# Query projection of all batches ahead of the loop, the odd key in column strips, and reordered gated attention in a six-layer kernel

## The chip, the cores and the metric

One core of a Trainium2 chip. The metric is device time in microseconds of one launch. Engines by the profile's names: PE is TensorE (PEld its weight loads), DVE is VectorE, ACT is ScalarE, POOL is GpSimd, SP is SyncE, which here issues most DMAs. PEclk is the share of TensorE's full clock that was granted; its two levels are 1.00 (2.4 GHz) and 0.50 (1.2 GHz).

## The reference

`x` has 8 batches of 64 rows of 256 numbers, all in float32. Six residual layers follow one another: cross attention, gated attention, a mixture of experts with ReLU, cross attention with grouped queries (GQA below), rotary attention, and experts with GELU. Each layer adds its result to x, computed from the normalised rows. The two that the change touches:

```python
# layer 2, gated attention: 16 query heads, 4 key heads, D = 128, 64 causal keys
qg, k, v = split(layernorm(x) @ w_qkv.T)
q, gate = split(qg)
q, k = rope(layernorm_head(q)), rope(layernorm_head(k))
out = softmax(causal(q @ k.T / sqrt(D))) @ v
x = x + (out * sigmoid(gate)) @ w_o.T

# layer 4, GQA: 16 query heads, 4 key heads, D = 128, keys = 1601 of context + 64 of x
q = rope(rms_norm(x_n @ Wq.T), draft_position_ids)
kv = concatenate([context, x_n])               # 1665 rows
k = rope(rms_norm(kv @ Wk.T), positions); v = kv @ Wv.T
x = x + softmax(q @ k.T * D ** -0.5) @ v @ Wo.T
```

## The kernel before

Every layer is a block of its own in which each engine follows an order written out by hand, with semaphores between them; a block ends when all engines are through. An engine runs its own list strictly in order.

**GQA** (`context_gqa`, lines 1002 to 1640, in the profile from 860 to 1942 us) loops over the 8 batches. The first parts of the next batch are written into the end of each pass, so that the loop turns in the middle of the work. One pass has these stages:

- *Key stage.* The work is cut into 18 units (`UNITS`): two of queries (8 heads each, 512 columns) and 16 of keys (4 column ranges `COLS` of some 416 keys times 4 key heads). For each, TensorE projects (`unit`: 32 matmul records of 64 columns at L1392 for a query unit, 4 of 416 at L1402 for a key unit; the profile shows two records for a float32 product) into one of three banks of PSUM. ScalarE squares it (L1282), VectorE rotates it (`rotate`: a product with the cosines at L1571 and two halves with the sines at L1578), GpSimd adds both (L1232) and later multiplies by the reciprocal root (L1242). TensorE sums the squares over the head with a matrix of ones: for queries a full 128x512 product (L1418), for keys four products in strips of 32 columns (L1421). ScalarE takes Ln and Exp of the sums (L1303, L1308) and makes bfloat16 copies (`low_copy`, L1313). SyncE sends the four rows of roots through DRAM to spread them over the partitions (`spread_roots`). Values of some key tiles are projected in between (`values`, L1430).
- *Trials.* 32 bfloat16 products of queries with keys (L1452), each reduced to its maximum by VectorE (L1589); value tiles between them (`VALUES_BY_TRIAL`). Then the peaks are turned and spread (L1486 to L1493).
- *Score stage.* 14 key tiles (`KEYS`), thirteen of 128 keys and the last of one key, for 1665 = 13 x 128 + 1. For each, TensorE makes the scores (`scores`, L1466, two banks), VectorE adds the negative peaks (L1606), ScalarE takes Exp (L1365), TensorE weighs (`weigh`, L1479). Between the tiles VectorE makes the angles of the batch after next (`angle_step`, six steps, L1525 to L1537), and normalises the rows of the next batch, which TensorE turns (L161) and VectorE copies behind the context (L1544).
- *Tail.* VectorE divides by the sums (L1622, L1627), TensorE projects query unit 0 of the next batch, turns the attention rows (L1509), projects query unit 1, and makes the output projection (L1515). VectorE rotates both query units and writes y (L1635, L1638), SyncE stores y (L1201).

Ahead of the loop stand the loads, the norm of batch 0, its angles and tables, and the angles of batch 1.

**Gated attention** (`gated_and_relu`, lines 1663 to 2133, from 602 to 809 us) loops over 4 tiles of 128 rows. Per tile TensorE projects 5 units of raw heads and one of values (`project`, L1904), then 4 units of gates (`project_gates`, L1915), all through the two banks of `proj_ps`. ScalarE copies the raw units (L1807), VectorE takes statistics of each head and normalises (L2017, L2037), TensorE turns (`turn_heads`, L1927), ScalarE scales (L1838), VectorE and GpSimd rotate (`rotate`, L2046, L2052, L1789, L1792). Then scores (L1941), softmax (VectorE L2184 to L2197, GpSimd, ScalarE L2212), `weigh`, the gates (L2069) and the output projection (L1972). The norm of tile t + 2, and the projections, heads and gates of tile t + 1 run inside tile t. The sigmoid needs another table of ScalarE than Ln and Exp do.

## Time and profile before

| what | us |
|---|---|
| median of 3 runs | 2100.24 |
| lowest and highest | 2096.96, 2111.49 |
| the profiled execution | 2100.95 |
| its span | 2099.2 |
| TensorE busy | 1795.8 (86%) |
| mean granted clock of TensorE | 0.925 |

The span runs from the first to the last instruction; some 1.75 us lie around it. Busy time is a sum over a whole span: which engine holds a stage up has to be read from that stage.

### The profile page before, as it was taken

The page shows a single profiled execution, that of the slowest core. Times are in us where ns is not written, and L with a number is a line of the kernel's source. Part 1 is how long each engine was busy: PE and PEld are TensorE (multiplying, and loading weights), DVE is VectorE, ACT ScalarE, POOL GpSimd, SP SyncE. Part 2 cuts the span into 40 slices and gives each one's busy share as a digit, 9 for nine tenths or more (in the row PEclk, how much of TensorE's full clock was granted, in tenths as well). Part 3 has the DMA queues.
Part 4 walks back from the last instruction along what each step waited for, and adds up shares of the span by engine and source line. Part 5 has one row for each costly group of instructions (what it writes and reads, how often), then busy time and mean ns, then how long its engine had stood idle before and what let it go on. Part 6 is the DMA issues. An engine that isn't in the chain of part 4 may idle for free. (4 is left out here: it accounts for less than half of the span.)

```text
span 2099.2 us, 38176 instructions
## 1 busy us (share of the span) xinstructions
PE 1795.8 (86%) x13990; PEld 1204.4 (57%) x13998; DVE 1273.5 (61%) x2463; ACT 899.5 (43%) x1485; POOL 558.9 (27%) x555
## 2 busy tenths in 40 slices
PE   5788787888666877699999999999999999999457
PEld 2455554555435664438567485683855838658244
DVE  6466446555525764586665856648567486574574
ACT  5455653566334432263352633526335263352223
POOL 5033312331213340060421504206033060330110
PEclk9999998999877998699999998989989899898678
DMA  4775377455830003120110101102011020110200
GB/s 133 161 192 131 96 163 184 113 131 129 211 121 15 9 16 144 58 66 32 53 64 20 65 31 57 59 20 65 31 53 64 5 80 31 44 40 0 68 16 26
DMA packets 91561, 157.53 MB, mean 75 GB/s; under 512 B 12185, under 2 KB 82744, under 8 KB 90683
## 3 DMA queue, kind: packets, MB, share of 16 engines
q1 hardware_dynamic: 58074, 103.16, 15.1%
q10 hardware_dynamic: 33376, 52.79, 11.6%
q8 instruction: 82, 1.34, 0.3%
q14 instruction: 29, 0.23, 0.0%
HBM read 132.88 MB, written 23.05 MB: 74 GB/s over the span
## 5 line engine op out<-in xcount | busy, mean ns | idle before, releaser
L1606 DVE TENSOR_TENSOR gqa_work<-gqa_big_ps,gqa_work 128x512 f32<-128x512 f32 x224 | 152.4, 689 | 135.0 <-PE gqa_big_ps L1466 118.8
L1479 PEld LDWEIGHTS gqa_pv_ps<-gqa_v,gqa_work 128*128 128x128 f32 (+1 forms) x1792 | 215.1, 191 | 9.0 <-issue 3.5
L1479 PE MATMUL gqa_pv_ps<-gqa_v,gqa_work 128*128 128x129 f32 (+1 forms) x1792 | 218.0, 275 | 0.0
L1365 ACT ACTIVATE gqa_work<-gqa_work 128x1024 f32<-128x1024 f32 x112 | 118.4, 1057 | 227.3 <-DVE gqa_work L1606 227.3
L1466 PE MATMUL gqa_big_ps<-gqa_q,gqa_k 128*128 128x256 f32 (+1 forms) x896 | 213.0, 381 | 0.0
L1402 PE MATMUL gqa_big_ps<-gqa_weights_ctxT,gated_weights_wqk 128*128 128x416 f32 (+1 forms) x512 | 199.3, 529 | 11.2 <-DVE gqa_by_sin L1578 11.2
L1430 PE MATMUL gqa_pv_ps<-gated_weights_wv,gqa_weights_ctxT 128*128 128x512 f32 x416 | 198.5, 600 | 6.1 <-ACT gqa_v L1296 6.1
L1578 DVE SCALAR_TENSOR_TENSOR gqa_by_sin<-gqa_big_ps,gqa_norm_w,gqa_sin 64x416 f32<-64x416 f32 (+2 forms) x292 | 193.5, 663 | 6.8
L1466 PEld LDWEIGHTS gqa_big_ps<-gqa_q,gqa_k 128*128 128x128 f32 (+1 forms) x896 | 155.2, 183 | 32.1 <-DVE gqa_work L1606 6.9
L1232 POOL TENSOR_TENSOR gqa_q<-gqa_q,gqa_by_sin 128x512 f32<-128x512 f32 x16 | 20.3, 1269 | 575.0 <-DVE gqa_by_sin L1578 575.0
L1589 DVE TENSOR_REDUCE gqa_peaks<-gqa_big_ps 128x1 f32<-128x416 f32 (+1 forms) x256 | 134.1, 583 | 43.3 <-PE gqa_big_ps L1452 43.3
L1402 PEld LDWEIGHTS gqa_big_ps<-gqa_weights_ctxT,gated_weights_wqk 128*128 128x128 f32 x512 | 91.6, 190 | 119.3 <-issue 67.3
L1232 POOL TENSOR_TENSOR gqa_k<-gqa_k,gqa_by_sin 128x416 f32<-128x416 f32 (+1 forms) x128 | 127.2, 993 | 116.3 <-DVE gqa_by_sin L1578 113.7
L1282 ACT ACTIVATE gqa_square<-gqa_big_ps 128x416 f32<-128x416 f32 (+2 forms) x146 | 76.7, 526 | 147.5 <-PE gqa_big_ps L1402 46.4
L1242 POOL TENSOR_TENSOR gqa_k<-gqa_k,gqa_work 128x416 f32<-128x416 f32 (+1 forms) x128 | 134.3, 1070 | 7.9 <-DMA gqa_work<-gqa_rstd_rows 7.9
L499 POOL TENSOR_TENSOR cross_k_square<-cross_k_square 128x448 f32<-128x448 f32 (+1 forms) x32 | 33.1, 1033 | 348.2 <-ACT cross_k_square L560 348.2
L1430 PEld LDWEIGHTS gqa_pv_ps<-gated_weights_wv,gqa_weights_ctxT 128*128 128x128 f32 x416 | 77.5, 191 | 78.4 <-issue 61.0
L1571 DVE SCALAR_TENSOR_TENSOR gqa_k<-gqa_big_ps,gqa_norm_w,gqa_cos 128x416 f32<-128x416 f32 (+1 forms) x128 | 83.4, 651 | 46.1 <-ACT gqa_square L1282 42.3
L623 ACT COPY cross_v<-cross_kv_ps 128x256 f32<-128x256 f32 (+1 forms) x112 | 40.1, 372 | 164.4 <-PE cross_kv_ps L722 124.8
L636 ACT ACTIVATE cross_prob<-cross_big_ps,cross_key_bias 128x1024 f32<-128x1024 f32 (+1 forms) x88 | 96.2, 1109 | 25.9 <-PE cross_big_ps L778 25.0
L778 PE MATMUL cross_big_ps<-cross_q_stack,cross_k_stack 128*128 128x64 bf16 (+2 forms) x1792 | 75.1, 198 | 33.3 <-issue 20.0
L1392 PE MATMUL gqa_big_ps<-gqa_xnT,gated_weights_wqk 128*128 128x64 f32 x576 | 99.7, 355 | 0.5 <-DVE gqa_xnT L147 0.5
(424 smaller groups left out, 3244.3 us busy)
## 6 DMA issues: line engine op xcount, KB each, us to landing
cross_k_stack<-cross_k_spread ACTq DMA_DIRECT2D x32, 672.0 KB, 13.6
gqa_work<-gqa_rstd_rows SPq DMA_DIRECT2D x24, 832.0 KB, 4.9
cross_k_stack<-cross_k_spread ACTq DMA_DIRECT2D x32, 528.8 KB, 9.8
gqa_weights_ctxT<-in_ctxT SPq DMA_DIRECT2D x7, 1601.0 KB, 6.5
cross_k_spread<-cross_k_parts SPq DMA_DIRECT2D x24, 448.0 KB, 6.5
cross_k_spread<-cross_k_parts SPq DMA_DIRECT2D x24, 352.5 KB, 2.7
gqa_pos<-in_pos SPq DMA_DIRECT2D x10, 800.5 KB, 4.2
gqa_work<-gqa_rstd_rows SPq DMA_DIRECT2D x8, 834.0 KB, 4.2
```

The source lines that it names most:

```text
L636: a.activation(prob[0:n, j % 2, :, :], big_ps[0:n, both:both + 2, :].rearrange("p c (g k) -> p (c g) k", g=4), ACT.Exp, bias=bias).then_in ...
L1232: g.tensor_tensor(exact, exact, view(by_sin[:, u % 2, :]), ALU.add).then_inc(summed.sem, 1)
L1242: g.tensor_tensor(exact, exact, view(reciprocal_root(u)), ALU.mult).then_inc(rope_done.sem, 1)
L1365: a.activation(now, now, ACT.Exp).then_inc(prob_done.sem, 1)
L1392: mm = pe.matmul(big_ps[:, u % 3, h * SEQ:(h + 1) * SEQ], wq[:, m, head * D:(head + 1) * D], N.xnT[:, m, :], start=(m == 0), stop=(m == CH ...
L1402: mm = pe.matmul(big_ps[:, u % 3, 0:hi - lo], wk[:, m, g * D:(g + 1) * D], ctxT[:, m, lo:hi], start=(m == 0), stop=(m == CH - 1))
L1430: mm = pe.matmul(value_bank(j)[0:n, :], ctxT[:, m, lo:lo + n], wv[:, m, :], start=(m == 0), stop=(m == CH - 1))
L1466: mm = pe.matmul(bank[:, g % 2 * 256:g % 2 * 256 + 256], k_sb[:, g, lo:lo + n], q_sb[:, 4 * g:4 * g + 4, :], start=(g % 2 == 0), stop=(g % ...
L1479: mm = pe.matmul(pv_ps[:, i // 3, i % 3 * 129:i % 3 * 129 + 129], prob[0:n, j % SLOTS, i, :], v_sb[0:n, j, i // 2, :], start=(j == 0 and i ...
L1578: last = v.scalar_tensor_tensor(view(by_sin[:, u % 2, :])[dst], raw[src], norm_w[src, which:which + 1], table(sin[src, :]), ALU.mult, ALU. ...
L1589: v.tensor_reduce(peaks[:, c, i:i + 1], big_ps[:, step % 4, 0:COLS[c][1] - COLS[c][0]], AX.X, ALU.max).then_inc(peak_done.sem, 1)
L1606: v.tensor_tensor(prob[0:n, j % SLOTS, 4 * half:4 * half + 4, :].rearrange("p i k -> p (i k)"), big_ps[0:n, 2 * (j % 2) + half, :], peak_r ...
```

## The change

Three parts. GQA normalises all 512 rows ahead of the loop, in four tiles, and projects the queries of all batches with 32 products of 512 columns. `move_head` on ScalarE and VectorE carries each head to a stage buffer, SyncE stores it to DRAM in four parts of 1 MB, and `copy_stage` keeps the first batch's. In the loop SyncE loads 512 KB of queries per batch (`load_queries`) behind the previous ones' last use; VectorE rotates them after the score tiles 3 and 7, ScalarE squares them after tile 1 and takes roots after 4 and 7, TensorE sums the squares after 2 and 5, GpSimd adds, and multiplies behind the last score. The key stage has 16 units, of which three are projected and two rotated in the tail (`AHEAD`). The rows of x behind the context are stored and loaded as `tails`. Key 0 becomes the odd key, in place 11 of the tiles (`LONE`): its scores for the four key heads and its values stand in four column strips of 32, and its weighing takes 128 rows of which four count. In gated attention the heads of the first tile are turned ahead of its gates and rotated ahead of the next tile's norm, two units of each next projection go ahead of the scores, and `finish` and `copy_rows` go into the rotation of the next tile. A cut of the diff:

```diff
 # GQA, constants
-    KEYS = [(k, min(P, ALL - k)) for k in range(0, ALL, P)]
+    LONE = 11
+    KEYS = [(1 + k * P, P) for k in range(TILES_OF_KEYS)]
+    KEYS.insert(LONE, (0, 1))
-    UNITS = Q_UNITS + KV * len(COLS)
+    UNITS = KV * len(COLS)
+    AHEAD = 3
-    VALUES_BY_UNIT = {1: 0, 5: 1, 9: 2, 17: 3}
-    VALUES_BY_TRIAL = {1: 4, 5: 5, 9: 6, 13: 7, 17: 8, 21: 9, 25: 10, 29: 11}
+    VALUES_BY_UNIT = {2: 0, 5: 1, 9: 2, 15: 3}
+    VALUES_BY_TRIAL = {1: 4, 5: 5, 9: 6, 13: 7, 17: 8, 21: 9, 25: 10, 27: LONE}
-    ANGLE_AFTER = {2: 1, 4: 2, 5: 3, 7: 4, 10: 5, 12: 6}
+    ANGLE_AFTER = {2: 1, 4: 2, 5: 3, 8: 4, 10: 5, 12: 6}
+    QUERY_AFTER = {3: 0, 7: 1}
 # SyncE, per batch
-                    sp.wait_ge(N.xn_done.sem, N.xn_done.at(b))
-                    sp.dma_start(N.x[:, :], x_in[b + 1]).then_inc(N.x_loaded.sem, 16)
...
                     sp.dma_start(ctxT[:, :, 0:CTX], ctx_in[b + 1]).then_inc(ctx_loaded.sem, 16)
+                    load_tail(b + 1)
+                    queries_used(b + 1)
+                        load_queries(queries)
                     sp.wait_ge(y_done.sem, y_done.at(b))
 # SyncE, ahead of the loop
+                for k in range(STAGES):
+                    last = (k + 1) * HEADS_PER_STAGE // 2
+                    sp.wait_ge(even_moved.sem, even_moved.at(0, last))
+                    sp.wait_ge(odd_moved.sem, odd_moved.at(0, last))
+                    sp.dma_start(q_rows[...], stage[:, k % 2, :, :]).then_inc(q_stored[k % 2].sem, 16)
 # GpSimd, behind the last key multiply of a batch
+                    for u in range(Q_UNITS):
+                        query_add(b + 1, u)
+                    g.wait_ge(score_done.sem, score_done.at(b, 2 * len(KEYS)))
+                    for u in range(Q_UNITS):
+                        query_multiply(b + 1, u)
 # TensorE, ahead of the loop
+                for head in range(H):
+                    if head >= 4:
+                        moved(head - 4)
+                    for m in range(CH):
+                        mm = pe.matmul(head_bank(head), wq[:, m, head * D:(head + 1) * D], xnT_all[:, m, :],
+                                       start=(m == 0), stop=(m == CH - 1))
 # TensorE, the odd key: values, scores, weighing
+                                    mm = pe.matmul(misc_ps[STRIP * g:STRIP * g + STRIP, 0:D], ctxT[:, m, 0:STRIP],
+                                                   wv[:, m, g * D:(g + 1) * D], ...)
+                                    mm = pe.matmul(big_ps[STRIP * g:STRIP * g + STRIP, 2 * (j % 2) + half, 0:2 * P],
+                                                   k_sb[:, g, 0:STRIP], q_sb[:, 4 * g:4 * g + 4, :], start=True, stop=True)
+                                mm = pe.matmul(pv_ps[...], prob_lone[:, i % 2 * P:(i % 2 + 1) * P], v_lone[:, i // 2, :], ...)
 # TensorE, score stage and tail
-                        if j == 7:
+                        if j == 2:
                             pe.wait_ge(v_copied.sem, v_copied.at(b, len(KEYS)))
-                            N.tensor(pe, b + 1, K.ident)
-                    unit(b + 1, 0)
+                            query_sums(b + 1, 0)
+                        if j == 5:
+                            query_sums(b + 1, 1)
+                    for u in range(AHEAD - 1):
+                        unit(b + 1, u)
                     pe.wait_ge(attn_done.sem, attn_done.at(b))
...
-                    unit(b + 1, 1)
+                    unit(b + 1, AHEAD - 1)
 # gated attention, TensorE
-                project(0)
+                project(0, range(UNITS + 1))
+                turn_heads(0)
                 project_gates(0)
                 turn_rows(1)
-                turn_heads(0)
+                project(1, range(2))
                 scores(0)
                 for t in range(TILES):
                     if t + 1 < TILES:
-                        project(t + 1)
+                        project(t + 1, range(2, UNITS + 1))
...
                     if t + 2 < TILES:
                         turn_rows(t + 2)
+                        project(t + 2, range(2))
                     if t + 1 < TILES:
                         scores(t + 1)
 # gated attention, ScalarE and VectorE
-                N.scalar(a, 1)
-                make_gates(0)
                 scale_heads(0)
+                N.scalar(a, 1)
+                make_gates(0)
...
                         if n >= 1:
                             real_parts(t, n - 1)
+                        if n == UNITS - 2 and t > 0:
+                            finish(t - 1)
+                            if t + 1 < TILES:
+                                copy_rows(t + 1)
...
                 N.statistics(v, 1)
+                rotate(0)
                 N.normalise(v, 1)
                 copy_rows(1)
-                rotate(0)
```

## Rows read from the trace of the kernel before

**Rows 1.** The page, part 1: busy us (share) xinstructions of each engine

```profile
PE 1795.8 (86%) x13990; PEld 1204.4 (57%) x13998; DVE 1273.5 (61%) x2463; ACT 899.5 (43%) x1485; POOL 558.9 (27%) x555
```

**Rows 2.** Busy time by stretch: a tail, a key stage, a score stage of GQA

```profile
core 0: us, PE busy (x) PEld busy (x) DVE busy (x) ACT busy (x) POOL busy (x), PEclk, DMA share, GB/s
1523.00:1542.00 19.00, 19.00 (x108) 16.39 (x108) 7.16 (x18) 2.64 (x5) 2.54 (x2) 0.64 0.00 0
1542.00:1581.00 39.00, 35.80 (x116) 15.46 (x114) 31.88 (x50) 20.13 (x40) 24.34 (x24) 1.00 0.29 93
1609.50:1656.40 46.90, 46.90 (x323) 42.82 (x322) 25.53 (x36) 14.75 (x17) 0.00 (x0) 1.00 0.10 35
```

**Rows 3.** SyncE's timeline, stores of y: start us, length, engine, line, operation

```profile
1016.82 0.56 SPq L1201 DMA_DIRECT2D x_after<-gqa_y  x1
...
1143.44 0.55 SPq L1201 DMA_DIRECT2D x_after<-gqa_y  x1
...
1276.58 0.56 SPq L1201 DMA_DIRECT2D x_after<-gqa_y  x1
...
1808.98 0.54 SPq L1201 DMA_DIRECT2D x_after<-gqa_y  x1
```

**Rows 4.** Timeline of TensorE, the first tail, at full clock

```profile
1003.77 3.79 PE L1392 MATMUL gqa_big_ps<-gqa_xnT,gated_weights_wqk 128*128 128x64 f32 x32
...
1011.89 3.67 PE L1515 MATMUL gqa_misc_ps<-gqa_weights_wo,gqa_work 128*64 128x256 f32 x32
...
1019.57 1.02 PE L1418 MATMUL gqa_pv_ps<-gqa_square,const_ones 128*128 128x512 f32 x2
```

**Rows 5.** Timeline of TensorE, the fifth tail: second query unit

```profile
1529.63 6.93 PE L1392 MATMUL gqa_big_ps<-gqa_xnT,gated_weights_wqk 128*128 128x64 f32 x32
```

**Rows 6.** Timeline of VectorE, a key stage: first and last rotation

```profile
1544.70 0.65 DVE L1571 SCALAR_TENSOR_TENSOR gqa_k<-gqa_big_ps,gqa_norm_w,gqa_cos 128x417 f32<-128x417 f32 x1 [2.03 <-ACT gqa_square L1282]
...
1579.57 1.31 DVE L1578 SCALAR_TENSOR_TENSOR gqa_by_sin<-gqa_big_ps,gqa_norm_w,gqa_sin 64x416 f32<-64x416 f32 x2
```

**Rows 7.** Timeline of TensorE inside the first key stage

```profile
908.08 1.88 PE L1430 MATMUL gqa_pv_ps<-gated_weights_wv,gqa_weights_ctxT 128*128 128x512 f32 x4
909.89 0.91 PE L1421 MATMUL gqa_pv_ps<-gqa_square,const_ones 128*32 128x416 f32 x8
910.72 4.46 PE L1402 MATMUL gqa_big_ps<-gqa_weights_ctxT,gated_weights_wqk 128*128 128x416 f32 x12
```

**Rows 8.** Timeline of VectorE around the first tail

```profile
1004.22 2.16 DVE L1627 TENSOR_SCALAR gqa_work<-gqa_pv_ps,gqa_inv 128x128 f32<-128x128 f32 x8
...
1018.69 0.65 DVE L1571 SCALAR_TENSOR_TENSOR gqa_k<-gqa_big_ps,gqa_norm_w,gqa_cos 128x417 f32<-128x417 f32 x1 [2.03 <-ACT gqa_square L1282]
```

**Rows 9.** Timeline of VectorE, score stage, an angle step

```profile
1507.60 1.88 DVE L1535 SCALAR_TENSOR_TENSOR gqa_angle<-gqa_turns,gqa_angle 128x1665 f32<-128x1665 f32 x1
```

**Rows 10.** Timelines of TensorE and VectorE at the start of GQA

```profile
868.43 13.92 PE L1392 MATMUL gqa_big_ps<-gqa_xnT,gated_weights_wqk 128*128 128x64 f32 x64 [0.48 <-DVE gqa_xnT L147]
...
893.57 0.65 DVE L1571 SCALAR_TENSOR_TENSOR gqa_k<-gqa_big_ps,gqa_norm_w,gqa_cos 128x417 f32<-128x417 f32 x1
```

**Rows 11.** Timeline of TensorE: the odd key's score products and values

```profile
1515.70 1.89 PE L1466 MATMUL gqa_big_ps<-gqa_q,gqa_k 128*1 128x256 f32 x8
...
1607.72 1.88 PE L1430 MATMUL gqa_misc_ps<-gated_weights_wv,gqa_weights_ctxT 128*1 128x512 f32 x4
```

**Rows 12.** Gated attention: timelines of TensorE, VectorE, ScalarE

```profile
652.88 3.69 PE L1941 MATMUL gated_score_ps<-gated_rope 64*64 64x64 f32 x128 [10.62 <-POOL gated_rope L1792]
...
697.76 3.69 PE L1941 MATMUL gated_score_ps<-gated_rope 64*64 64x64 f32 x128 [3.82 <-POOL gated_rope L1792]
...
629.00 0.18 DVE L138 BATCH_NORM_AGGREGATE gated_ln_mean_var<-gated_ln_stats 128x2 f32<-128x6 f32 x1
...
639.69 0.69 DVE L2046 TENSOR_TENSOR gated_by_cos<-gated_turned,gated_cos 128x512 f32<-128x512 f32 x1 [0.99 <-ACT gated_turned L1838]
...
663.23 1.15 ACT L2212 ACTIVATE gated_prob<-gated_shifted 128x512 f32<-128x512 f32 x2
```

**Rows 13.** Timeline of VectorE: the table product beside GpSimd

```profile
642.84 1.75 DVE L2046 TENSOR_TENSOR gated_by_cos<-gated_turned,gated_cos 128x512 f32<-128x512 f32 x1
```

More of the change, by code:

```diff
@@ L1087, in context_gqa @@
         consts_set = S.sig("consts_set", per=4)
-        ones_set = S.sig("ones_set", per=2)
+        ones_set = S.sig("ones_set", per=4)
         paused = S.sig("paused")
@@ L1290, in _ @@
                 for u in range(Q_UNITS):
+                    query_squares(0, u)
+                for u in range(Q_UNITS):
+                    query_power(0, u)
+                for u in range(AHEAD):
                     squares(0, u)
@@ L1295, in copy_values @@
                         a.wait_ge(v_done.sem, v_done.at(b, j + 1))
-                        a.copy(v_sb[0:n, j, :, 0:D], value_bank(j)[0:n, :].rearrange("p (g d) -> p g d", g=KV)).then_inc(v_copied.sem, 1)
+                        if j == LONE:
+                            for g in range(KV):
+                                row = slice(STRIP * g, STRIP * g + 1)
+                                last = a.copy(v_lone[row, g, 0:D], misc_ps[row, 0:D])
+                            last.then_inc(v_copied.sem, 1)
+                            return
+                        a.copy(v_sb[0:n, PLACE[j], :, 0:D], value_bank(j)[0:n, :].rearrange("p (g d) -> p g d", g=KV)).then_inc(v_copied.sem, 1)
                     def power(n):
@@ L1310, in low_copy @@
                     def low_copy(u):
-                        width, which, view, table, exact, low = unit_views(u)
+                        width, view, table, exact, low = unit_views(u)
                         a.wait_ge(rope_done.sem, rope_done.at(b, u + 1))
                         a.copy(low, exact).then_inc(low_done.sem, 1)
-                    for u in range(Q_UNITS, UNITS):
+                    for u in range(AHEAD, UNITS):
                         squares(b, u)
-                        if u == 2:
+                        if u == 4:
+                            copy_values(0)
+                        if u == 5:
@@ L1373, in _ @@
                                              turned_ps[m].rearrange("p (i k) -> p i k", i=4)).then_inc(attnT_done.sem, 1)
-                    for u in range(Q_UNITS):
-                        squares(b + 1, u)
+                    squares(b + 1, AHEAD - 1)
                     a.wait_ge(out_done.sem, out_done.at(b))
@@ new lines, in _ @@
+                for t in range(TILES):
+                    pe.wait_ge(xn_done.sem, xn_done.at(0, t + 1))
+                    for c in range(CH):
+                        turn = pe.transpose(pv_ps[:, c, t * P:(t + 1) * P], xn_all[:, t, c * P:(c + 1) * P], K.ident[:, :])
+                    turn.then_inc(turned.sem, 1)
+                for c in range(CH):
+                    pe.wait_ge(xnT_done[c].sem, xnT_done[c].at(0))
+                for head in range(H):
+                    if head >= 4:
+                        moved(head - 4)
+                    for m in range(CH):
+                        mm = pe.matmul(head_bank(head), wq[:, m, head * D:(head + 1) * D], xnT_all[:, m, :],
+                                       start=(m == 0), stop=(m == CH - 1))
+                    mm.then_inc(head_done.sem, 1)
@@ L1410, in _ @@
+                for u in range(AHEAD):
+                    moved(H - 4 + u)
+                    unit(0, u)
+                moved(H - 1)
+                for u in range(Q_UNITS):
+                    query_sums(0, u)
                 with pe.Fori(0, BATCH) as b:
@@ L1629, in _ @@
                     last.then_inc(attn_done.sem, 1)
-                    for u in range(Q_UNITS):
+                    for u in range(AHEAD - 1):
                         rotate(b + 1, u)
@@ L1892, in consumed, with project @@
                         pe.wait_ge(gate_done.sem, gate_done.at(t, q - UNITS))
-                def project(t):
+                def project(t, units):
                     pe.wait_ge(N.xnT_done.sem, N.xnT_done.at(t))
-                    for q in range(UNITS + 1):
+                    for q in units:
                         if q >= 2:
```

479 lines of the change are left out of this document (327 added, 152 removed).

## The prediction

> **What bounds the kernel now.** I read the page first: TensorE is busy 86% of the span [rows 1]. An average cannot price three redesigns, so I went to the busy times by stretch, over one batch of the grouped-query stage (here GQA), which repeats eight times from 860 to 1942 us. Four stretches: the tail between two batches (TensorE busy all 19.0 us at a granted clock of 0.64), the key stage (39 us), the trials, which I leave as they are, and the scores (46.9 us, TensorE busy 46.9) [rows 2]. Then SyncE's timeline for the period: its stores of y stand 126.6 us apart (1016.82 to 1143.44), then 133.2, then 133.1 each (five periods from 1143.44 take 665.5 with 1808.98) [rows 3]. What differs is the tail. At full clock a query unit lasts 3.8 us and the output projection 3.7 [rows 4]; in the slow tails the second query unit lasts 6.93 [rows 5]. That query unit is 32 weight loads, each feeding 64 columns only.
>
> Inside the key stage VectorE sets the pace: a rotation is 0.65 + 1.31 us and two gaps of 0.03, 2.03, and the sixteen take from 1544.70 to 1580.88, 36.2 us for 32.5 of work [rows 6]. TensorE there needs 1.45 us for a key unit (4.46 for three, less the drain of the last), 1.81 for a value tile (909.89 - 908.08), 0.83 for a set of square sums (910.72 - 909.89) [rows 7]. The score stage is TensorE's: no idle, 46.9 / 14 = 3.35 us per key tile.
>
> **Part 1, queries ahead.** *Tail.* Now: two query units (3.6 each without their drain) and the turns of the attention rows (0.9) fill the 8.1 us from 1003.77 to the output projection at 1011.89 [rows 4]. New: two key units (2 x 1.45 = 2.9, to 1006.7), by when VectorE has the attention rows at 1006.4 (1004.22 + 2.16) [rows 8]; turns 0.9, third key unit 1.45, so 1009.0, and the projection starts 2.9 us earlier. I take full clock here, since the 64-column units, the only thing in the tail that keeps the array mostly loading weights, are gone; the other case is a rival.
>
> *Key stage.* Now its first rotation is at 1018.69, held by a unit projected only after the output projection [rows 8]. New: two rotations are done in the tail under the transposes and the projection, and the third unit is ready, so rotation 3 starts when y is written: projection ends 1012.6, y about 1.3 more, 1013.9. That is 4.8 earlier. Then 14 rotations x 2.03 = 28.4, plus 2.5 for the stalls at group borders (36.2 - 32.5 = 3.7 now, the largest of them at the first unit) = 30.9 against 36.2: 5.3 less. TensorE's side of it is 13 x 1.45 + 4 x 1.81 + 4 x 0.83 = 29.4, so the two are close and I expect no more than this. Sum: -10.1 a period. Bounds: -5 if the first stalls stay, -12 if all go.
>
> *Score stage.* It gains two full-width square sums, 1.02 each with a drain of some 0.15 that overlaps [rows 4]: +1.7 (they leave a stretch that VectorE bounds, so nothing comes back but what is counted). VectorE gains two query rotations, the key rotation of 0.65 + 1.31 scaled from 416 to 512 columns, 2.4 us each [rows 6]. An angle step of 1.88 us goes between the shifts without a delay [rows 9]; 2.4 is 0.5 over that, and I take 0.25 each, +0.5 (bounds 0 and 4.8). ScalarE is busy 14.8 of the 46.9 us [rows 2], so its squares and roots cost nothing, and they wait for a query load issued in the batch before. If that cover were gone they would cost their own 3.8 us. The two GpSimd multiplies wait for the last score and end under the tail. The waits added on SyncE (queries used) stand ahead of the store of y only; it is ready some 5 us after that rotation, hidden.
>
> *Start.* Now the first key rotation comes at 893.57, the trials at 893.57 + 36.2 = 929.8. New: four row tiles are normalised instead of one (+2 on 868.43, where the query units begin [rows 10]), then 16 heads at 1.8 us (a 512-column pair of products, as a value tile [rows 7]) = 28.8, plus 3 for a start at half clock (the query units there take 13.92 for 64 records, 0.217 each [rows 10]) = to 902.2. Moves, copies and angle steps are spread under it; behind the last head come a move and a copy (1.1), angle steps (2.9), two query rotations (4.8), two key rotations (4.1): rotation 3 at 915.1, trials at 946.0. +16.2 once. The store of 4.2 MB in four parts runs beside: bounds 12 and 30, the upper if the double buffer holds the heads up by some 4 us a stage.
>
> **Part 2, the odd key.** Its 4 score products cost a full tile's 1.8 us, its values 1.81 [rows 11]. In strips of 32 columns four products of 416 columns lie side by side in 0.83 [rows 7]: for 256 columns 0.55, for 2 x 128 columns 0.6. That is -1.2 and -1.2. VectorE gets four adds of 32x256 for two of 1x512, +0.3; ScalarE's four small copies, for which the peak turn now waits, are hidden under the last four trials. The weighing stays eight full products. Bounds: 0 if strips do not overlap, -2.6.
>
> **Period:** -10.1 + 1.7 + 0.5 - 2.4 + 0.3 = -10.0 from 126.6, so 116.6. Seven periods: now 126.6 + 6 x 133.1 = 925.2, new 816.2: -109.0. First batch: +16.2 - 2.9 + 0.1 (the last four terms) = +13.4. GQA: -95.6.
>
> **Part 3, gated attention.** *First tile.* Scores start at 652.88 after TensorE stood idle 10.6 us for the rotated heads; rotation began at 639.69, behind the gates, while the second tile's statistics were done at 629.2 [rows 12]. Heads turned ahead of gates let it begin there: -10.5. Two units of the next projection now stand ahead of the scores, +3.6 after a wait for the second tile's turn: scores at 647.3, -5.6. *Periods.* From scores to scores 44.9 [rows 12]. Copying two raw units ahead of the softmax frees ScalarE: its exponentials start at 663.23, 6.7 after the scores' end (652.88 + 3.69), behind two copies and a table load [rows 12]; they can start 3.3 earlier, and everything to the next rotation hangs behind. Back comes 0.7: the two hoisted units (3.6) start a little into the idle 3.82 ahead of the next scores [rows 12], for they wait for y and the turned rows, and end just past the rotation. So -2.6, -2.6 and (none hoisted) -3.3. Part 3: -14. Bounds: -4 and -22.
>
> A rule speaks against this part. VectorE's table product takes 0.69 us alone and 1.75 when GpSimd multiplies beside it [rows 13]. The Trainium skill, page SBUF — State Buffer, section Who interferes with whom, says that a VectorE instruction with two SBUF inputs contends with a GpSimd one that reads SBUF, and that copies and scalings in the two-port mode do too. The trace agrees for the first. By the second, GpSimd's first sine product (1.3) would now meet the head normalisation in the first tile, and the gain be 1.3 smaller; once, inside the bounds.
>
> **Sum:** -95.6 - 14 = -109.6 from the profiled execution's own 2100.95 us (span 2099.2 and 1.75 around it; the median of three is 2100.24, so no correction): 1991 us.
>
> **The rivals.**
> A, the half clock stays in the tails. For it: it came in six of eight tails with the same work ahead, and a transposing stretch remains. Against: what loaded weights for 64 columns is gone. Price: key units 4.4 at full clock become up to 8.8, the projection 3.67 up to 7.3, of which I count half: about +5 in six tails, 2021.
> B, slower: the half clock spreads over the key stage. Place: TensorE's 29.4 us there between VectorE's waits; at half clock 58.8 against VectorE's 30.9, +28 in each of eight batches, +5 in each of eight tails: 2255. It turns into a loss once more than half the stage runs so (110/8 = 13.7 us a batch). Against: that stage has 1.00 now with TensorE at 92% [rows 2], and gets denser.
> C, query work breaks the score stage's pace: rotations at their full 4.8 us less 0.5, eight times, +34: 2025. For: 2.4 is over the gap. Against: VectorE is busy 25.5 of 46.9 us there [rows 2].
> D, the start is held by the stores: +14, 2005.
> E, the strips do not do what they say: +2.4 x 8 = +19, 2010. Against: [rows 7].
>
> **How the numbers follow.** Forecast 0.60 (own range 1975 to 2008, from the bounds of the key stage, the start and part 3), A 0.19, C 0.09, D 0.06, E 0.04, B 0.02. The range of eight in ten: 1962 to 2040, which takes in A and C and most of their sum, and leaves out B. A measurement of this kernel tells about 1% from no change: faster by over 1% has all but B and a pile of mishaps, 0.96; within 1% 0.02; slower 0.02.
>
> **What would show it.** Right: stores of y 115 to 119 us apart from the first to the last, the tail's clock at 1.00, the output projection some 5 us behind the first key unit of a tail; first rotation in the loop near 915; odd key's score products in 0.6; first gated scores near 647 and about 42 apart. Wrong: periods of 122 or two kinds of period (A), shift-adds late behind query rotations (C), heads waiting for stores (D). The prediction falls if the key stage still takes 36 us, or the tail's clock stays at 0.64.

## The result, and the profile after

The changed kernel takes 1971.3 us (median of four runs, 1968.98 to 1973.72) against 2098.6 us for the kernel before on the same chip (2096.66 to 2111.49): a ratio of 0.938, 95% interval 0.935 to 0.942. Forecast 1991, range 1962 to 2040. The profiled executions have spans of 1969.2 and 2099.2 us, 130.0 apart, and their accounts are made here against each other.

The page first. TensorE's share is the same 86% as in [rows 1], of a shorter span; as before, it tells nothing of where the time went.

```profile
PE 1690.6 (86%) x13588; PEld 1109.0 (56%) x13588; DVE 1275.6 (65%) x2465; ACT 906.6 (46%) x1509; POOL 565.5 (29%) x564
```

SyncE's timeline answers to [rows 3]: the stores of y.

```profile
1008.31 0.57 SPq L1278 DMA_DIRECT2D x_after<-gqa_y  x1
...
1122.58 0.55 SPq L1278 DMA_DIRECT2D x_after<-gqa_y  x1
...
1237.24 0.55 SPq L1278 DMA_DIRECT2D x_after<-gqa_y  x1
...
1809.24 0.52 SPq L1304 DMA_DIRECT2D x_after<-gqa_y  x1
```

114.3 and 114.7 us apart, and seven periods take 800.9: there is one kind of period now (114.4), where there were 126.6 and six of 133.1 (925.3). Next the busy times by stretch, cut as in [rows 2]: the fifth tail up to the store of y, the key stage behind it, the score stage.

```profile
1447.19:1466.19 19.00, 19.00 (x130) 14.56 (x129) 10.42 (x25) 5.04 (x8) 4.64 (x4) 1.00 0.00 0
1466.09:1496.04 29.95, 28.15 (x98) 12.48 (x96) 27.32 (x42) 16.52 (x33) 19.76 (x20) 1.00 0.32 100
1524.00:1570.50 46.50, 46.50 (x326) 42.74 (x325) 28.86 (x39) 17.35 (x21) 5.05 (x4) 1.00 0.14 48
```

The tail's granted clock is 1.00 for 0.64, the fourteen rotations take 30.0 us where sixteen took 36.2, and the score stage takes 46.5 for 46.9. Inside that tail, TensorE (answers to [rows 4, 5]):

```profile
1456.22 2.96 PE L1547 MATMUL gqa_big_ps<-gqa_weights_ctxT,gated_weights_wqk 128*128 128x417 f32 x8
...
1459.91 1.56 PE L1547 MATMUL gqa_big_ps<-gqa_weights_ctxT,gated_weights_wqk 128*128 128x417 f32 x4
1461.40 3.67 PE L1707 MATMUL gqa_misc_ps<-gqa_weights_wo,gqa_work 128*64 128x256 f32 x32
```

and VectorE (to [rows 8]), whose last number in brackets is what it waited for:

```profile
1461.55 1.32 DVE L1804 SCALAR_TENSOR_TENSOR gqa_by_sin<-gqa_big_ps,gqa_norm_w,gqa_sin 64x417 f32<-64x417 f32 x2
1465.12 0.42 DVE L1884 TENSOR_TENSOR gqa_residual<-gqa_misc_ps,gqa_residual 64x256 f32<-64x256 f32 x1 [2.25 <-PE gqa_misc_ps L1707]
...
1466.09 0.65 DVE L1795 SCALAR_TENSOR_TENSOR gqa_k<-gqa_big_ps,gqa_norm_w,gqa_cos 128x417 f32<-128x417 f32 x1
```

The output projection starts 5.2 us behind the tail's first unit (8.1 before), the third rotation 9.9 behind it (14.9 before). The new work of the score stage, from both timelines (odd key's values, scores and weighing; one of two square sums; one of two query rotations):

```profile
1514.74 0.64 PE L1600 MATMUL gqa_misc_ps<-gated_weights_wv,gqa_weights_ctxT 128*32 128x128 f32 x16
1534.54 1.02 PE L1559 MATMUL gqa_misc_ps<-gqa_square,const_ones 128*128 128x512 f32 x2
1557.44 0.64 PE L1642 MATMUL gqa_big_ps<-gqa_q,gqa_k 128*32 128x256 f32 x8
1565.13 1.95 PE L1662 MATMUL gqa_pv_ps<-gqa_v_lone,gqa_prob_lone 128*128 128x129 f32 x16
```
```profile
1530.05 0.74 DVE L1811 SCALAR_TENSOR_TENSOR gqa_q_next<-gqa_q_raw,gqa_norm_w,gqa_cos 128x512 f32<-128x512 f32 x1
1530.83 1.51 DVE L1816 SCALAR_TENSOR_TENSOR gqa_by_sin<-gqa_q_raw,gqa_norm_w,gqa_sin 64x512 f32<-64x512 f32 x2
1558.17 1.73 DVE L1852 TENSOR_TENSOR gqa_prob_lone<-gqa_big_ps,gqa_work 32x256 f32<-32x256 f32 x4
```

Gated attention on TensorE (to [rows 12]): first projection, gates, hoisted units, first scores; and ScalarE's first exponential.

```profile
600.34 10.81 PE L2153 MATMUL gated_proj_ps<-gated_weights_wqk,gated_xnT 128*128 128x512 f32 x20 [0.61 <-DVE gated_xnT L147]
...
623.20 8.09 PE L2164 MATMUL gated_proj_ps<-gated_xnT,gated_wg 128*128 128x128 f32 x64
...
636.35 6.44 PE L2153 MATMUL gated_proj_ps<-gated_weights_wqk,gated_xnT 128*128 128x512 f32 x8 [0.58 <-DVE gated_xnT L147]
642.72 2.10 PE L2190 MATMUL gated_score_ps<-gated_rope 64*64 64x64 f32 x128
```
```profile
647.45 0.63 ACT L2465 ACTIVATE gated_prob<-gated_shifted 128x512 f32<-128x512 f32 x1 [2.73 <-POOL gated_shifted L2455]
```

To account for the 130 us I take three marks: the first projection of gated attention (607.36 before, 600.34 after), GQA's first load on SyncE (860.38 and 836.51), and the stores of y. Ahead of the first mark nothing was changed, yet 7.0 us are gone there; in the twelve other runs of this study that mark lies anywhere from 592.9 to 604.0, so I count it as chance and judge every edit from mark to mark. Gated attention: 253.0 to 236.2, -16.9. GQA's first load to the first y: 156.4 to 171.8, +15.4. Seven periods: 925.3 to 800.9, -124.4. Behind, where nothing was changed either: +2.9. Together -130.0.

A stretch between two marks varies too, though less. The periods of one kernel repeat within some 0.5 us where the tails have the same clock, but the gated stretch takes 234.7 to 239.1 us (235.9 in the mean) in the eight traces of this study that have the changed kernel's gated attention, and 250.2 to 255.0 (252.7) in the four that have the old one. The gain of 16.8 between the means is clear of this; a difference of 2 or 3 us between single traces there is not.

### The profile page after: what moved, and what is told of

It is laid out like the page before. It is cut to its first block and busy times, and to the rows that moved or that the text cites. A ratio compares the mean times of both kernels' runs of the same rounds, so it can differ in the third digit from the quotient of the medians.

```text
span 1969.2 us, 37427 instructions
## 1 busy us (share of the span) xinstructions
PE 1690.6 (86%) x13588; PEld 1109.0 (56%) x13588; DVE 1275.6 (65%) x2465; ACT 906.6 (46%) x1509; POOL 565.5 (29%) x564
## 5 line engine op out<-in xcount | busy, mean ns | idle before, releaser
L1856 DVE TENSOR_TENSOR gqa_work<-gqa_big_ps,gqa_work 128x512 f32<-128x512 f32 x208 | 140.8, 690 | 121.1 <-PE gqa_big_ps L1648 103.9
L1668 PEld LDWEIGHTS gqa_pv_ps<-gqa_v,gqa_work 128*128 128x128 f32 x1664 | 199.7, 191 | 7.4 <-ACT gqa_work L1511 3.3
L1668 PE MATMUL gqa_pv_ps<-gqa_v,gqa_work 128*128 128x129 f32 x1664 | 202.2, 275 | 0.0
L1648 PE MATMUL gqa_big_ps<-gqa_q,gqa_k 128*128 128x256 f32 x832 | 198.0, 381 | 1.2 <-DVE gqa_peaks L1832 1.2
L1606 PE MATMUL gqa_pv_ps<-gated_weights_wv,gqa_weights_ctxT 128*128 128x512 f32 x384 | 186.5, 609 | 3.0 <-ACT gqa_v L1442 3.0
L1804 DVE SCALAR_TENSOR_TENSOR gqa_by_sin<-gqa_big_ps,gqa_norm_w,gqa_sin 64x416 f32<-64x416 f32 (+1 forms) x260 | 169.1, 650 | 6.2 <-POOL gqa_k L1340 0.2
L1648 PEld LDWEIGHTS gqa_big_ps<-gqa_q,gqa_k 128*128 128x128 f32 x832 | 151.9, 190 | 31.2 <-issue 11.5
L1832 DVE TENSOR_REDUCE gqa_peaks<-gqa_big_ps 128x1 f32<-128x416 f32 (+1 forms) x256 | 133.7, 583 | 41.9 <-PE gqa_big_ps L1628 41.9
L1388 ACT ACTIVATE gqa_square<-gqa_big_ps 128x416 f32<-128x416 f32 (+1 forms) x131 | 67.1, 514 | 136.4 <-PE gqa_big_ps L1547 90.5
L1323 POOL TENSOR_TENSOR gqa_q_next<-gqa_q_next,gqa_by_sin 128x512 f32<-128x512 f32 x18 | 23.3, 1297 | 357.6 <-DVE gqa_by_sin L1816 357.6
L623 ACT COPY cross_v<-cross_kv_ps 128x256 f32<-128x256 f32 (+1 forms) x112 | 40.0, 372 | 161.3 <-PE cross_kv_ps L722 127.0
L793 PE MATMUL cross_pv_ps<-cross_prob,cross_v 128*32 128x64 f32 (+2 forms) x3584 | 76.8, 227 | 22.4 <-ACT cross_prob L636 18.8
## 6 DMA issues: line engine op xcount, KB each, us to landing
cross_k_stack<-cross_k_spread ACTq DMA_DIRECT2D x32, 672.0 KB, 13.4
```

The source lines that it names most:

```text
L1606: mm = pe.matmul(value_bank(j)[0:n, :], ctxT[:, m, lo:lo + n], wv[:, m, :], start=(m == 0), stop=(m == CH - 1))
L1648: mm = pe.matmul(bank[:, g % 2 * 256:g % 2 * 256 + 256], k_sb[:, g, lo:lo + n], q_sb[:, 4 * g:4 * g + 4, :], start=(g % 2 == 0), stop=(g % ...
L1668: mm = pe.matmul(pv_ps[:, i // 3, i % 3 * 129:i % 3 * 129 + 129], prob[0:n, j % SLOTS, i, :], v_sb[0:n, PLACE[j], i // 2, :], start=(j == ...
L1804: last = v.scalar_tensor_tensor(view(by_sin[:, u % 2, :])[dst], raw[src], norm_w[src, 0:1], table(sin[src, :]), ALU.mult, ALU.mult)
L1832: v.tensor_reduce(peaks[:, c, i:i + 1], big_ps[:, step % 4, 0:COLS[c][1] - COLS[c][0]], AX.X, ALU.max).then_inc(peak_done.sem, 1)
L1856: v.tensor_tensor(prob[0:n, j % SLOTS, 4 * half:4 * half + 4, :].rearrange("p i k -> p (i k)"), big_ps[0:n, 2 * (j % 2) + half, :], peak_r ...
```

## The experiments

The three redesigns stand in different stages, so the first question is whether they add up; the second, what lifted the clock; then what each term of a period cost. Twelve kernels ran. Four were timed four to ten times, and have an interval here; the other eight were timed once, so their totals carry the chance of one execution, and their eight tails and seven periods are what to read. The periods to compare with are 114.4 and 126.6/133.1.

**Parts alone.** The first is the kernel before with the gated attention of after, the second the kernel after with that of before.

> The kernel before with the new order of the gated attention alone. My theory (the three parts stand in different stages and add up): -14 to -17 us against before, all of it between the start of gated attention and the start of GQA, the periods of GQA unchanged at 126.6 and 133. Rival (the stages share a loss, for example the clock that gated attention leaves behind): GQA moves by more than 2 us as well.

> The kernel after with the gated attention of before, so parts 1 and 2 alone. My theory: -105 to -112 us against before, stores of y 114.4 us apart throughout. Rival: part of the faster periods or of the start came by way of the gated stage; then the sum of this run and the gated one misses -127 by more than 4 us.

Measured: 2087.9 us for the first, a ratio of 0.993 (0.990 to 0.997), and 1987.5 for the second, 0.946 (0.939 to 0.952), against 2099.6 for the kernel before beside them. The first gives -11.7 us by the medians, less than the 14 to 17 expected. From mark to mark it has gated attention at 236.2 us, what the changed kernel has, so that stage gives -16.8 here as well. But GQA moved, by more than the 2 us of the rival: its first load to first y takes 161.3 instead of 156.4, and its first two periods 129.9 and 135.0 instead of 126.6 and 133.1. The first two tails now have a clock of 0.82 where they had 1.00, which costs 3.3 us in each, and the third 0.59 for 0.64; the other 1.6 us ahead of the first y stand at GQA's start, which stays at half clock longer. That the new gated attention brought this about isn't shown: it is one trace, and the last section comes back to it. The second run has 114.3 to 114.7 throughout, as expected, and -112.1 by the medians. The two gains add up to -123.8 against -127.3 for the whole change, within the 4 us of the rival.

**What lifted the clock?** The prediction names the query units of 64 columns. Two kernels put such work back into the tail of the changed kernel, narrow in one, wide in the other:

```diff
                     for u in range(AHEAD - 1):
                         unit(b + 1, u)
+                    pe.wait_ge(q_log_done.sem, q_log_done.at(b + 1, Q_UNITS))
+                    for k in range(32):   # wide: range(8), and 0:256 for 0:64
+                        pe.matmul(misc_ps[:, 0:64], wq[:, k % 2, (k // 2) * D:(k // 2 + 1) * D],
+                                  ctxT[:, k % 2, 0:64], start=True, stop=True)
                     pe.wait_ge(attn_done.sem, attn_done.at(b))
...
                     unit(b + 1, AHEAD - 1)
+                    # the same lines again
```

> The kernel after with 64 products of 64 columns added to each tail (32 ahead of the turns of the attention rows, 32 behind them), their results read by nobody: as much TensorE work as the two query units that left the tail. If such products bring the half clock: some of the eight tails show 0.5 to 0.7, as six of eight did before, with the products at 0.217 us instead of 0.113; then two kinds of period, about 120 and about 127 to 132. Rival (the clock was lifted by something else, such as the shorter wait for the attention rows or the third rotation out of the loop's way): tails at 1.00 throughout and equal periods of 114.4 + 7.2 less up to 2.2 of slack, 119.5 to 121.5.

> The kernel after with 16 products of 256 columns added to each tail in the same two places, as long at full clock (0.45 us each, 7.2 us a tail) as the narrow ones of the run beside it, their results read by nobody. If the narrowness brings the half clock: full clock in all tails, equal periods of 119.5 to 121.5. Rival (the length of the tail, or the wait of all engines for it, brings it): the same low clock and the same two kinds of period as in the run with the narrow ones.

TensorE's timeline of the first, in its second tail, and the 19 us up to the store of y by stretch (TensorE alone), first narrow, then wide:

```profile
1132.87 7.25 PE L1710 MATMUL gqa_misc_ps<-gqa_weights_ctxT,gated_weights_wqk 128*128 128x64 f32 x64
```
```profile
1125.82:1144.82 19.00, 19.00 (x157) 1.00 0.00 0
```
```profile
1119.85:1138.85 19.00, 19.00 (x109) 1.00 0.00 0
```

The 32 products of each place are 64 records (a product of these sizes is two), so the narrow run had twice the narrow work that I meant, 128 records and 14.5 us a tail: periods of 128.5 to 128.8, kernel 2078.1. Even so all eight tails have 1.00 and every record takes 0.113 us. The wide run has 1.00 too, periods of 121.2 to 121.6 (2028.5). In this tail narrow products do not bring the half clock. My reason for the clean tail is down, though not the clean tail.

**The odd key left out.** These two were made to price the odd key; one of them named the cause of the clock.

```diff
-    KEYS.insert(LONE, (0, 1))           # the kernel after, and what uses LONE
...
-    KEYS = [(k, min(P, ALL - k)) for k in range(0, ALL, P)]    # the kernel before
+    KEYS = [(k, P) for k in range(0, ALL - 1, P)]
```

> The kernel after without the odd key altogether (12 trials' value copies, its scores, its adds, exponential and weighing left out; its share of the peaks stays). My theory prices the odd key by its rows at 0.64 + 0.64 + 1.95 = 3.2 us of TensorE, 0.64 of it among the trials where VectorE sets the pace: 2.6 to 3.2 us less a period, 111.2 to 111.8, the kernel 21 to 26 us below after. Rival (its four VectorE adds of 1.73 and four copies also hold someone up): 4 us or more a period. Rival (it hides in a wait): under 1.5.

> The kernel before without its last tile of one key. My theory: 1.8 of scores, 1.95 of weighing and 1.81 of values, 5.0 to 5.6 us less a period (126.6 to about 121.3, 133.1 to about 127.8), 40 to 45 us in all. With the run beside it this gives what the strips are worth: 2.0 to 2.8 a period. Rival (strips buy nothing where VectorE sets the pace): both runs save the same to within 1 us a period.

After without it: 1945.8 us, periods of 111.5 to 112.1, in the mean 111.8, -2.6. Before without it: 2021.0 us, 78 less and not 40 to 45. All its periods are 121.5 to 121.8, and all its tails, with both query units in them, look like this one, where the kernel before has 0.64:

```profile
1231.05:1250.05 19.00, 19.00 (x160) 1.00 0.00 0
```

So the half clock goes when the one-key tile goes, with the narrow query units left where they were. Against the undisturbed period of 126.6 its own price is 4.9 us, in strips 2.6: the strips are worth 2.3 a period. In the kernel before that tile is the last of a batch. TensorE's timeline there, third tail (the 48 records are the last three tiles' weighing, whose final 16 read one row of weights and data, for the tile has one key), and the granted clock in steps of 2 us:

```profile
1249.44 1.89 PE L1466 MATMUL gqa_big_ps<-gqa_q,gqa_k 128*1 128x256 f32 x8
1251.26 5.82 PE L1479 MATMUL gqa_pv_ps<-gqa_v,gqa_work 128*128 128x129 f32 x48
1257.01 4.85 PE L1392 MATMUL gqa_big_ps<-gqa_xnT,gated_weights_wqk 128*128 128x64 f32 x32
```
```profile
1257.10:1259.10 2.00, 2.00 (x19) 1.00 0.00 0
1259.10:1261.10 2.00, 2.00 (x14) 0.60 0.00 0
1261.10:1263.10 2.00, 2.00 (x11) 0.50 0.00 0
...
1273.10:1275.10 2.00, 2.00 (x20) 0.99 0.00 0
```

The clock falls from full (2.4 GHz) to half (1.2 GHz) some 2 us behind the one-key weighing and is back 14 us later, while TensorE is never idle. Two kernels try the cause from both ends: the kernel before with its one-key tile, in its old form, moved two places up; and the kernel after with the wide products of above reading one row.

```diff
     KEYS = [(k, min(P, ALL - k)) for k in range(0, ALL, P)]
+    KEYS.insert(11, KEYS.pop())
...
-                        pe.matmul(misc_ps[:, 0:256], wq[:, k % 2, ...], ctxT[:, k % 2, 0:256], ...)
+                        pe.matmul(misc_ps[:, 0:256], wq[0:1, k % 2, ...], ctxT[0:1, k % 2, 0:256], ...)
```

> The kernel before with its tile of one key, still in its old form, taken from the last place in the order of the key tiles to the twelfth, two full tiles behind it; nothing else is changed and nothing left out. The run without that tile had all eight tails at full clock although the query units of 64 columns stood in them, so my first theory (those units bring the half clock) is down. New theory N (one-key products right ahead of the tail's narrow work let the clock fall): all tails at 1.00, periods of 126.6 throughout, 39 us less than before with six tails mended, 2058 to 2064. Rival M (one-key products anywhere in the score stage do it): the half clock comes earlier, over full key tiles, or stays in the tails: 2090 or more.

> The kernel after with the 16 products of 256 columns of the earlier run added to each tail, in the same two places, but reading one row of weights and data where that run read 128; results read by nobody. If products that use few of the array's rows bring the half clock: tails below 0.9 where the run with 128 rows had 1.00, periods of 125 or more against its 121.4. Rival (narrow moving data must come with them, as in the kernel before): 1.00 and 121.4.

One line moved takes 41.6 us off the kernel before: 2053.7 us against 2095.2 beside it, ratio 0.980 (0.978 to 0.983), below the 2058 that I had set as the lower end. Six of its seven periods are 126.4 to 126.6. The odd one is 128.4, and shows that the tile has not become harmless: in that batch the three last weighings, of which the one-key tile's is now the first, take 7.46 us instead of 5.82 and the clock dips, but it is back ahead of the next query unit. So it can dip with no narrow work about, over full tiles. TensorE's row, then by stretch that batch (24 us, clock 0.93) and the same stretch a batch later:

```profile
1245.61 7.46 PE L1480 MATMUL gqa_pv_ps<-gqa_v,gqa_work 1*128 1x129 f32 x48
```
```profile
1242.00:1266.00 24.00, 24.00 (x181) 0.93 0.00 0
1369.00:1393.00 24.00, 24.00 (x188) 1.00 0.00 0
```

The one-row products bring the half clock into tails that have no narrow query work and no one-key tile: 2068.8 us, periods of 126.6 to 130.0 against 121.4 with 128 rows, and, over 11 us that end 1 us ahead of the store of y, a clock of 0.57 to 0.74 in all eight tails. The lowest and the highest of these, then TensorE's timeline of the second tail (one-row products, turns, third unit, one-row products, projection):

```profile
1385.30:1396.30 11.00, 11.00 (x46) 0.57 0.00 0
1511.90:1522.90 11.00, 11.00 (x52) 0.74 0.00 0
```

```profile
1119.79 4.75 PE L1700 MATMUL gqa_misc_ps<-gqa_weights_ctxT,gated_weights_wqk 1*128 1x256 f32 x15
1124.46 1.11 PE L1705 MATMUL gqa_big_ps<-const_ident,gqa_work 128*128 128x128 f32 x4
...
1128.85 4.23 PE L1710 MATMUL gqa_misc_ps<-gqa_weights_ctxT,gated_weights_wqk 1*128 1x256 f32 x16
1133.02 6.48 PE L1715 MATMUL gqa_misc_ps<-gqa_weights_wo,gqa_work 128*64 128x256 f32 x32
```

The cost falls on what comes behind: the projection takes 6.48 us instead of 3.67.

**The terms of the score stage.** One kernel does three quarters of each query rotation once more, into a tile that is free then; the other repeats each query square sum.

```diff
+                            rotate_twice(b, QUERY_AFTER[j])     # six of the eight heads
                             rotate_queries(b + 1, QUERY_AFTER[j])
...
+                            pe.wait_ge(q_square_done.sem, q_square_done.at(b + 1, 1))
+                            pe.matmul(misc_ps[:, :], K.ones[:, :], query_square(0), start=True, stop=True)
                             query_sums(b + 1, 0)                # and so for unit 1
```

> The kernel after with three quarters of each query rotation done once more in the score stage (six of eight heads, 1.8 us each time, results read by nobody). If the rotations hid in VectorE's slack with room left: at most +0.5 us a period. If they hide with nothing to spare (4.1 us between two adds of the same key where TensorE gives 3.35): 1 to 3 us a period, the adds behind them late and TensorE idle there. My prediction charged 0.25 for each rotation; I expect +1 to +2.

> The kernel after with each query square sum in the score stage done twice (one product of 512 columns more, 0.85 to 1.0 us each, the second overwrites the first). If the sums stand fully on TensorE's path there, as I predicted: +1.7 to +2.0 us a period. Rival (they fill a wait and cost nothing, which would explain that the stage came out 1.7 shorter than predicted): under +0.5.

The doubled rotations cost nothing: periods of 114.3 to 114.7 (1974.4 us). I expected +1 to +2. In the changed kernel VectorE waits 1.83 us for TensorE behind the angle step that follows the first rotation; with that rotation doubled this wait is gone, and TensorE is not held up. The doubled sums cost 1.8: 115.9 to 116.4, in the mean 116.2 (1986.5 us). They stand fully on TensorE's path, as the prediction had it.

**The order of gated attention, and three moves more.** One kernel takes back the order of the first tile alone (gates ahead of heads, on ScalarE, TensorE and VectorE). The last makes three small moves:

```diff
-    VALUES_BY_UNIT = {2: 0, 5: 1, 9: 2, 15: 3}
+    VALUES_BY_UNIT = {4: 0, 5: 1, 9: 2, 15: 3}
...
-                    for u in range(AHEAD - 1):
+                    for u in range(AHEAD):
                         rotate(b + 1, u)
                     v.wait_ge(out_done.sem, out_done.at(b))
...
-                project(1, range(2))
                 scores(0)
+                project(1, range(2))
```

> The kernel after with the first tile of gated attention in its old order (gates, second tile's statistics and turn ahead of the heads), the two hoisted projection units left where they are. If the order of the first tile is worth what I worked out (rotation held by the gates, less the hoisted units): its first scores 6 to 9 us later against the start of the stage (48.0 us now), later distances unchanged at 38.9 and 40.5, the kernel 6 to 9 us above after. Rival (the next period swallows it, since the second tile is ahead then): first scores late, the start of GQA late by under 3.

> The kernel after with three small moves, nothing left out: the third key rotation also ahead of the writing of y, where VectorE sits idle 2.25 us; the first value tile projected behind the fourth unit instead of ahead of it; in the first tile of gated attention the scores ahead of the two hoisted projection units. Expected: periods of 112.4 to 112.9 instead of 114.4 (-1.5 to -2.0 each), first gated scores 3 to 6 us earlier, of which 2 to 5 stay: 1951 to 1958 in all, ratio to before 0.930 to 0.933. Rival (VectorE's key stage is held by the units TensorE gives it, not by when it starts): periods stay within 0.3 of 114.4.

With gates first the kernel takes 1970.1 us, 1 less than after: by the total alone the order would be worth nothing. From mark to mark, this run had the first projection at 592.94, 7.4 earlier than the changed kernel, in a part that is the same in both; from there to GQA's first load it takes 245.1 against 236.2. The order of the first tile is worth 9.0 of the stage's 16.9 us by these two traces (6 to 10 by the spread of the eight). At the first scores it is 4.6 (46.9 against 42.4 behind the mark), less than the 6 to 9 expected, at the second 7.6, at the third 6.0. So the distances did not stay as I expected (41.9 and 38.9 for 38.9 and 40.5), but the later tiles inherit the delay, where my rival had them swallow it.

The three moves: 1961.5 us (five runs), ratio to before 0.936 (0.934 to 0.938), which overlaps the changed kernel's own interval; 1951 to 1958 was expected. The marks say more. Gated attention takes 232.1, -4.1, with scores ahead of the hoisted units; that is 2.6 under the lowest of the eight traces without this move. The periods stay at 114.2 to 114.7: the rival was right, the other two moves together are worth nothing (they were not tried one by one). VectorE's timeline behind the tail shows why:

```profile
1110.51 1.32 DVE L1806 SCALAR_TENSOR_TENSOR gqa_by_sin<-gqa_big_ps,gqa_norm_w,gqa_sin 64x417 f32<-64x417 f32 x2
1112.21 0.42 DVE L1886 TENSOR_TENSOR gqa_residual<-gqa_misc_ps,gqa_residual 64x256 f32<-64x256 f32 x1 [0.38 <-PE gqa_misc_ps L1709]
...
1114.27 0.65 DVE L1797 SCALAR_TENSOR_TENSOR gqa_k<-gqa_big_ps,gqa_norm_w,gqa_cos 128x417 f32<-128x417 f32 x1 [1.09 <-ACT gqa_square L1390]
...
1121.30 0.65 DVE L1797 SCALAR_TENSOR_TENSOR gqa_k<-gqa_big_ps,gqa_norm_w,gqa_cos 128x416 f32<-128x416 f32 x1 [0.82 <-ACT gqa_square L1390]
...
1124.24 0.65 DVE L1797 SCALAR_TENSOR_TENSOR gqa_k<-gqa_big_ps,gqa_norm_w,gqa_cos 128x416 f32<-128x416 f32 x1 [0.94 <-ACT gqa_square L1390]
```

The wait of 2.25 ahead of y is filled (0.38), and comes back as 1.09, 0.82 and 0.94 behind it: a square waits for its unit, and the units come at TensorE's pace. So with two rotations out of the way it is TensorE's 29.4 us, as the prediction added them up, and not VectorE's 28.4 that set the key stage.

## Why the prediction was right, and where it was not

Forecast and profiled execution are 20 us apart (span 1989.2 against 1969.2). By the marks: GQA -109.0 instead of -95.6 (13.4), chance ahead of the first mark 7.0, gated attention 2.9, less 2.9 behind GQA (not in the forecast). The 7.0 and the 2.9 are chance. The measured 1971.3 lies in the range, but below the 1975 to 2008 that I gave for my own mechanism; without the chance it would stand at its lower end.

- **Tail and first rotation.** Projection 5.2 behind the first unit, as said; the first loop rotation 5.0 earlier than before, forecast 4.8. Right.
- **The clock.** Rival A did not come, and my first chance was well placed, but its ground was wrong: that the clean tail came all the same was luck. It is six tails of 6.5 us, 39 of the 109.6 forecast. "What loaded weights for 64 columns is gone" is not why the clock stays up: such products, twice as many, leave it at 1.00 in the changed kernel; in the kernel before both query units leave it at 1.00 once the one-key tile is gone; and that tile's place alone holds 41.6 us. So part 2, which I had priced at 2.1 a period (-2.4 and +0.3) without a word on the clock, is where the gain can be shown. Part 2 changed two things of that tile, its place and the one row that its weighing read (now 128), and only the place was tried by itself. Part 1 with the tile left last wasn't run either, so whether moving the query units would have been enough stays open. Against it: in the run with one-row products the clock falls in tails that have no query unit.
- **Key stage.** 30.0 us for the fourteen rotations, forecast 30.9. The two kernels without the odd key give the cleanest size: from a store of y to the end of the rotations 38.1 and 29.9, -8.2, where my terms give -7.2. The step is the 2.5 us charged for stalls at group borders; 1.6 remain (30.0 - 28.4). I had worked out TensorE's 29.4 as well, and then added stalls to VectorE's sum instead of taking the larger of the two; the run with the third rotation moved agrees that TensorE's sum is what counts.
- **Score stage.** Square sums +1.7 forecast; +1.8 by the run that repeats them. Strips -2.1; -2.3 by the two runs without the odd key. Rotations +0.5; 0. With the sums at +1.8 and the scores in strips at -1.2 the stage should take 47.5, and takes 46.5. The traces have 0.7 of that: the turn of the next batch's rows (0.36 with its gap) has left the stage together with their norm, and the last three weighings take 5.37 us for 5.75 (the old three include the one-key tile's). I had both at nothing. The trials give 0.4 back (27.6 for 28.4, where I had -1.2).
- **Period.** 114.4 for 116.6: 1.0 from the key stage and 1.7 from the score stage (46.5, where all my terms for it give 48.2), less 0.4 from the trials. Rivals B, C and E did not come.
- **Start.** +15.4 for +13.4, inside the bounds. The heads begin 12.8 us behind the first load where the single row tile let the query units begin at 8.1, so the three more row tiles cost 4.7 and not 2; the 16 heads themselves take 29.8 where I had 28.8 and 3 for the clock. Rival D did not come. The second of the runs on the parts alone has the same 171.7.
- **Gated attention.** -16.9 for -14. First scores 42.4 us behind the mark against 45.5, -3.1 where I had -5.6. The size that was off: the hoisted units take 6.44 us there, not 3.6, for the clock is at half in that stretch (0.50 to 0.52). The same state stands in [rows 12] in the scores' 3.69, and I had not applied it to what I put ahead of them. By the run with the three moves, some 4 us can be had by placing them behind. The distances between scores are 38.9, 40.5 and 38.6 (44.9, 44.6 and 42.2 before), so -6.0, -4.2 and -3.6 where I had -2.6, -2.6 and -3.3; with the -3.1 this is the stage's 16.9. The first exponential stands 4.7 behind the scores' start, not 10.4. I had counted 3.3 for the two copies and the table load, but not the 1.6 that the scores themselves give back (2.10 at full clock for 3.69).
- **The rule on shared ports.** The head normalisation of the first tile takes 6.24 us against 5.21 now that GpSimd's first sine product runs beside it, +1.0 for the 1.3 worked out; with the first tile's old order it takes 5.21 again. VectorE's row of the changed kernel, then of the kernel before:

```profile
615.99 6.24 DVE L2288 TENSOR_SCALAR gated_raw<-gated_raw,gated_head_mv,gated_head_rstd 128x128 f32<-128x128 f32 x20 [1.60 <-ACT gated_head_rstd L2071]
```
```profile
623.30 5.21 DVE L2037 TENSOR_SCALAR gated_raw<-gated_raw,gated_head_mv,gated_head_rstd 128x128 f32<-128x128 f32 x20 [1.60 <-ACT gated_head_rstd L1822]
```

The Trainium skill, page SBUF — State Buffer, section Who interferes with whom, is borne out; it is worth 1 us, once.

## What to carry to other kernels

A pass over a ragged remainder (here one key, one row) can cost more than its own records: 4.9 us of its own and 6.5 us of slower work behind it in this kernel. Try it between full tiles, and not ahead of a stretch whose end sets the time. Read a change by marks inside the trace when stages that nobody touched move by 7 us between executions, as with the run whose order was taken back, and look how far the same stretch differs between traces before you believe a few us. Where two engines' sums for a stage were close, the stage took the larger, and starting the other engine earlier bought nothing.

## What the hardware showed that I had not expected

TensorE's clock fell while the engine was busy without a gap, and what had run ahead of the fall were products that read one row of weights and data. With 128 rows, the same count and the same columns left it at 1.00; with one row, all eight tails fell to 0.57 to 0.74. The Trainium skill, page TensorE: Matmul & The Clock Gate, section What's actually happening, ties the clock to how busy the engine has been recently. By the busy time of the rows (19.00 of 19.00 us with either clock) these tails should have kept full speed; the measurement decides: in this kernel busy time alone does not say which clock comes. Between the two runs with added products the number of rows that these read is all that differs. Whether the one-key score products (one column of weights) add to it wasn't told apart; they were not tried by themselves.

The same work did not bring the same clock each time. The first two tails of the kernel before kept 1.00 with the very work that brought the other six to 0.64; in the run with the new gated attention alone they have 0.82; with the tile moved, one batch in eight dips. Whether what ran long before decides this, or whether it falls out differently from one execution to the next, isn't told apart: there is one trace of each, and the thirteen executions of the kernel before beside that run have mean clocks from 0.915 to 0.926.
